# Routed down product in three rounded terms, weights that travel with their rows, and another order of the last sum

### What is the reference?

```python
x = x + tanh(g_ffn[1]) * moe(layernorm(x))

def moe(x):                       # T = 1024 rows, H = 256, E = 8, K = 2, F = 176, FS = 352
    scores = softmax(x @ gate_weight.T)
    topk_w, topk_idx = top_k(scores, K)
    topk_w = topk_w / (sum(topk_w) + 1e-20)
    cw = zeros((T, E)).at[arange(T)[:, None], topk_idx].add(topk_w)
    g = silu(einsum('th,efh->tef', x, w_gate)) * einsum('th,efh->tef', x, w_up)
    expert_out = einsum('tef,ehf->teh', g, w_down)
    y = einsum('te,teh->th', cw, expert_out)
    return y + (silu(x @ sw_gate.T) * (x @ sw_up.T)) @ sw_down.T     # the shared expert
```

### What does the change do?

The routing weight, times the gate, is written into the scattered row itself (so a row has 258 words in place of 257), and is the scale of the copy that takes a block's result out of PSUM. The final sum becomes two wide additions per batch instead of four multiply-adds, reads the stored rows in four loads instead of two, and the last shared tile is added after all of it; the last batch's two tiles are stored by two queues. The down weights and the transposed hidden rows are split in a rounded and a low part as well, so down is six matmuls instead of two. The weight pieces become 19: five beside earlier heads, the others near the last heads and after them, two of them after the scatters. The routing weight's operations stand before the positions in the plan, and the first shared product is planned later.

```diff
@@ -38,14 +38,13 @@
 F2 = F // 2
 BLOCKS = 2 * T // P + E - 1
 SLOTS = 8 * T + (BLOCKS - 2 * T // P) * P
-ROW = DM + 1
+ROW = DM + 2
 XB_GROUPS = [1, 2, 4, 5, 5, 6]
 XB_GROUP = [g for g, n in enumerate(XB_GROUPS) for _ in range(n)]
 NYB = 3
 AHEAD = 5
 FSC = [(0, P), (P, P), (2 * P, FS - 2 * P)]
-WCHUNKS = 11
-EARLY_LOW = 8
+WCHUNKS = 19
 EPS = 1e-5
 MAGIC = 12582912.0
 
@@ -83,20 +82,20 @@
     "f_stat1": 5.9, "f_norm1": 6.15, "f_quant1": 6.5, "a_stat1": 15.48, "a_xn1": 16,
 
     "m_stat": 10.53, "m_xn": 11.7, "m_T": 11.91, "m_route": 12.73, "m_pick": 13.31, "m_mask": 14.3, "m_rank": 15.5, "m_pos": 16.2,
-    "m_weight": 17.3, "m_scatter": 16.8,
+    "m_weight": 15.9, "m_scatter": 16.8,
 
 }
 LAST = 16 * B + 9.4
 AFTER_HEADS = {
     "z_stat": 1.0, "z_xn": 3.0, "z_T": 5.0, "z_table": 4.5, "z_route": 7.0, "z_pick": 8.0, "z_mask": 9.5, "z_rank": 11.5, "z_pos": 13.0, "z_blocks": 14.0,
-    "z_weight": 21.0, "z_scatter": 14.0,
+    "z_weight": 12.0, "z_scatter": 14.0,
 }
 END = 16 * B + 10.2
 SHARED = {
     "s_gate": [-17, 0.2, 6.0, 13.0, 17.5],
     "s_up": [-12, 0.3, 8.0, 13.5, 17.6],
     "s_silu": [-3, 1.5, 9.0, 14.5, 19],
-    "s_mul": [-2.5, 3.5, 11, 17.2, 20],
+    "s_mul": [2.0, 3.5, 11, 17.2, 20],
     "s_T": [2.8, 9.3, 16.0, 19.5, 21.0],
     "s_hid": [3.0, 9.5, 16.1, 19.7, 21.2],
     "s_down": [3.5, 10.0, 16.5, 20.0, 22.0],
@@ -199,8 +198,8 @@
     for j in range(4):
         yield LAST + 0.2 * AFTER_HEADS["z_scatter"] + 0.01 * j, "z_scatter", 4 * (B - 1) + j
     for j in range(WCHUNKS):
-        yield END - 4.1 + 0.25 * j, "w_split", j
-        yield (END - 4.0 + 0.25 * j if j < EARLY_LOW else LAST + 0.2 * (4.5 + 0.1 * j)), "w_low", j
+        yield (END - 9.2 + j if j < 5 else END - 4.1 + 0.2 * (j - 5)), "w_split", j
+        yield (END - 9.05 + j if j < 5 else END - 3.8 + 0.2 * (j - 5) if j < 14 else LAST + 0.2 * ((4.5 if j < 17 else 16) + 0.1 * j)), "w_low", j
     for name, times in SHARED.items():
         for i, us in enumerate(times):
             yield LAST + 0.2 * us, name, i
...
@@ -373,10 +371,20 @@
         xn = [a.rearrange("p (i c) -> p i c", i=2) for a in [stage[:, 4096:4608]] + [work[:, 7424:7936]] * 3]
 
         GUH, GUL = [a.rearrange("p (k e f) -> p k e f", k=2, e=E) for a in (rA[:, 0:5632], elow[:, 0:5632])]
-        DN = [a.rearrange("p (e c) -> p e c", e=E) for a in (eraw[0:F2, 5632:7680], sraw[0:F2, 0:2048])]
+        DNH = [a.rearrange("p (e c) -> p e c", e=E) for a in (rA[0:F2, 5632:7680], stager[0:F2, 2048:4096])]
+        DNL = [a.rearrange("p (e c) -> p e c", e=E) for a in (elow[0:F2, 5632:7680], slow[0:F2, 0:2048])]
         shG = [sraw[:, 2048 + 704 * k:2752 + 704 * k] for k in range(2)]
         shD = sraw[:, 3456:4224].rearrange("p (c o) -> p c o", c=3)
-        weight_chunk = [slice(512 * j, 512 * j + 512) for j in range(WCHUNKS)]
+
+        def weight_chunk(j):
+            c_ = slice(512 * j, 512 * j + 512)
+            if j < 11:
+                return rA[:, c_], eraw[:, c_], elow[:, c_]
+            if j < 15:
+                return rA[0:F2, c_], eraw[0:F2, c_], elow[0:F2, c_]
+            at = 512 * (j - 15)
+            return stager[0:F2, 2048 + at:2560 + at], sraw[0:F2, at:at + 512], slow[0:F2, at:at + 512]
+
         sg = [work[:, 512 * i:512 * i + FS] for i in range(2)]
         hm = [work[:, 1024 + 512 * i:1024 + 512 * i + FS] for i in range(2)]
         yb = [work[:, 2048 + 256 * i:2304 + 256 * i] for i in range(NYB)]
@@ -384,7 +392,7 @@
         xrows = [work[:, 5120 + ROW * i:5120 + ROW * i + ROW] for i in range(10)] + [
             G[:, :, :].rearrange("p h o -> p (h o)")[:, ROW * i:ROW * i + ROW] for i in range(BLOCKS - 10)]
         bxH, bxL = [[stager[:, 512 * i + c:512 * i + c + 256] for i in range(2)] for c in (0, 256)]
-        bh = [stage[0:F2, 1024 + 512 * i:1024 + 512 * i + 256] for i in range(2)]
+        bhH, bhL = [[stager[0:F2, 1024 + 512 * i + c:1024 + 512 * i + c + 256] for i in range(2)] for c in (0, 256)]
         both = eraw[:, 0:4096].rearrange("p (i s c) -> p i s c", i=NT, s=2)
         xms = work[:, 7936:7936 + 4 * ROW].rearrange("p (i s c) -> p i s c", i=2, s=2)
         xms_id = work[:, 7936:7936 + 4 * ROW].bitcast(U32).rearrange("p (i s c) -> p i s c", i=2, s=2)
...
@@ -409,15 +417,20 @@
                      "x2_done prs prv_done G_done G_evac wkh wkl wqh wql "
                      "aln apow axn axT_done axTH axTL piece_done raw_done psq_done pnorm pT_done pT_evac "
                      "sc_done hmax exps hrec pnorm_done PT_done PT_evac U_done U_evac y_done x3_done "
-                     "mln mpow mxn mxT_done mxT_evac rl_done rneg rexp masked rank_done place_done xms_copy scattered blocks_ready "
-                     "wsplit wsplitL s_gate s_up silu_done mul_done hidT_done hid_lo down_done down_evac "
+                     "mln mpow mxn mxT_done mxT_evac rl_done rneg rexp masked weight_done rank_done place_done xms_copy scattered blocks_ready "
+                     "wsplit wsplitL s_gate s_up silu_done mul_done hidT_done hid_hi hid_lo down_done down_evac "
                      "b_xT b_xH b_xL b_gu out_done "
                      + " ".join(f"ld_xb{j}" for j in range(len(XB_GROUPS))) + " " + " ".join(f"stored{j}" for j in range(NYB)) + " "
-                     + "ld_both0 ld_both1"
+                     + "ld_both0 ld_both1 ld_both2 ld_both3"
                      ).split():
             s[name] = sem(name)
         block = ctx.enter_context(nc.Block())
 
+
+        def rows_out(queue, b):
+
+            queue.wait_ge(s["out_done"], b + 1)
+            queue.dma_start(d["out"][b].rearrange("(h p) c -> p h c", p=P), x[:, 2 * b:2 * b + 2, :]).then_inc(s["ld_out"], 16)
 
         @block.sync
         def _(sp):
@@ -473,13 +486,14 @@
             for j in range(NYB):
                 sp.wait_ge(s[f"stored{j}"], 16 * len(range(j, BLOCKS, NYB)))
             sp.wait_ge(s["b_gu"], BLOCKS)
-            for h in range(2):
-                sp.dma_start(both[:, 4 * h:4 * h + 4], d["by_slot"][0:2 * T, :].rearrange("(p i s) c -> p i s c", i=NT, s=2)[:, 4 * h:4 * h + 4]
-                             ).then_inc(s[f"ld_both{h}"], 16)
             for b in range(B):
-                sp.wait_ge(s["out_done"], 2 * b + 2)
-                sp.dma_start(d["out"][b].rearrange("(h p) c -> p h c", p=P), x[:, 2 * b:2 * b + 2, :]).then_inc(s["ld_out"], 16)
-            sp.wait_ge(s["ld_out"], 16 * B)
+                sp.dma_start(both[:, 2 * b:2 * b + 2], d["by_slot"][0:2 * T, :].rearrange("(p i s) c -> p i s c", i=NT, s=2)[:, 2 * b:2 * b + 2]
+                             ).then_inc(s[f"ld_both{b}"], 16)
+            for b in range(B - 1):
+                rows_out(sp, b)
+            sp.wait_ge(s["out_done"], B)
+            sp.dma_start(d["out"][B - 1, 0:P, :], x[:, NT - 2, :]).then_inc(s["ld_out"], 16)
+            sp.wait_ge(s["ld_out"], 16 * (B + 1))
 
 
         def three(pe, out, pairs):
@@ -861,10 +875,9 @@
                     pe.wait_ge(s["blocks_ready"], 1)
                 else:
                     pe.wait_ge(s["down_evac"], AHEAD + k - 1)
-                for c in range(2):
-                    last = pe.matmul(ps[:, 6 + k % 2, 0:DM], bh[k % 2][:, c * P:c * P + P], DN[c][:, bass.ds(e, 1), :],
-                                     start=(c == 0), stop=(c == 1))
-                last.then_inc(s["down_done"], 1)
+                three(pe, ps[:, 6 + k % 2, 0:DM],
+                      [(bhH[k % 2][:, c * P:c * P + P], bhL[k % 2][:, c * P:c * P + P], DNH[c][:, bass.ds(e, 1), :], DNL[c][:, bass.ds(e, 1), :])
+                       for c in range(2)]).then_inc(s["down_done"], 1)
 
             mine = dict(chunk=chunk, B=B_proj, C=C_proj, broadcast=broadcast, nsum=nsum, yT=yT, c_lnT=c_lnT, piece=piece, scores=scores, piece_T=piece_T, probs_T=probs_T, project_out=project_out, values=values,
                         f_xqT=f_xqT, f_up=f_up, f_hT=f_hT, f_down=f_down, G=value_out, a_lnT=a_lnT, m_T=m_T, m_route=m_route,
@@ -1107,10 +1120,13 @@
 
 
             def w_split(j):
-                c_ = weight_chunk[j]
+                high, raw, _ = weight_chunk(j)
                 act.wait_ge(s["piece_done"], 16 * B)
                 act.wait_ge(s["ld_routed"], 32)
-                act.copy(rA[:, c_], eraw[:, c_]).then_inc(s["wsplit"], 1)
+                if j >= 15:
+                    act.wait_ge(s["ld_shared"], 32)
+                    act.wait_ge(s["sc_done"], 14 * GRP)
+                act.copy(high, raw).then_inc(s["wsplit"], 1)
 
             def z_table(_):
                 act.preload_act_table_set("natural_log_exp_and_others")
@@ -1149,11 +1165,18 @@
                     act.wait_ge(s["mul_done"], AHEAD + k - 1)
                 act.activation(sg[k % 2][:, 0:F], ps[:, k % 2, 0:F], ACT.Silu).then_inc(s["silu_done"], 1)
 
+            def b_hH(k):
+                act.wait_ge(s["hidT_done"], AHEAD + k + 1)
+                if k >= 2:
+                    act.wait_ge(s["down_done"], AHEAD + k - 1)
```

(44 more changed lines are left out.)

### What does the profiler show before the change?

The page is one execution under the profiler, slowest core; times in us unless marked ns, Lnnn a source line. Parts: engine busy times, 40 slices in busy tenths (PEclk is TensorE's granted clock), DMA queues, the critical chain, the costliest instruction groups (busy, mean ns, idle before and its releaser), DMA issues.

```text
span 670.5 us, 9544 instructions
## 1 busy us (share of the span) xinstructions
PE 571.7 (85%) x2690; PEld 429.6 (64%) x2690; DVE 486.4 (73%) x1078; ACT 358.0 (53%) x799; POOL 425.1 (63%) x416
## 2 busy tenths in 40 slices
PE   5779778866695788999998979989999998889993
PEld 3444434533353577777777868878887886669982
DVE  4688889979897478786898867987667753534435
ACT  2987876676262483447743458534554457224430
POOL 1087879677394876667766957768876857404440
PEclk9988899987798798999999989999999999989997
DMA  8796011000001000000000000042000220035124
GB/s 293 280 355 206 0 63 57 7 0 1 0 0 32 0 1 0 1 1 1 0 1 9 25 1 1 1 168 74 9 1 1 86 57 1 32 99 148 64 78 166
DMA packets 12922, 38.93 MB, mean 58 GB/s; under 512 B 2720, under 2 KB 9248, under 8 KB 11016
## 3 DMA queue, kind: packets, MB, share of 16 engines
q1 hardware_dynamic: 11000, 33.21, 14.7%
q0 software_dynamic: 1872, 5.12, 2.2%
HBM read 32.15 MB, written 15.51 MB: 71 GB/s over the span
## 4 chain that ended last, share of the span: by engine, by line
PE 39%; DVE 16%; issue 6%; POOL 4%; ACT 3%; SPq 1%; DMA 1%; DVEq 0%; POOLq 0%; ACTq 0%
PE ps L489 9%; PE ps L707 6%; PE ps L732 5%; PE ps L743 4%; DVE hs L1489 3%; PE ps L865 3%; PE ps L719 2%; PE ps L779 2%; PE ps L695 2%; DVE rr L1461 2%; DVE x L1660 1%; DVE stage L1481 1%; ACT work L1092 1%; PE ps L821 1%; DVE stage L1483 1%
## 5 line engine op out<-in xcount | busy, mean ns | idle before, releaser
L1092 ACT ACTIVATE work<-ps,hs,rq 128x256 f32<-128x256 f32 x128 | 71.1, 560 | 112.4 <-DVE hs L1494 112.3
L1707 POOL TENSOR_TENSOR work<-work,bcz 128x512 f32<-128x512 f32 x64 | 81.9, 1288 | 21.7 <-DVE work L1320 21.6
L562 PE MATMUL ps<-work,nwin 128*128 128x512 f32 x128 | 72.7, 652 | 13.2 <-DVE stage L1326 7.1
L1752 POOL TENSOR_TENSOR work<-work 128x512 f32<-128x512 f32 x60 | 62.4, 1040 | 28.4 <-ACT work L1085 27.9
L1489 DVE TENSOR_REDUCE hs<-ps 128x2 f32<-128x512 f32 x64 | 44.0, 688 | 43.4 <-PE ps L707 43.3
L1772 POOL TENSOR_TENSOR work<-work,hs 128x512 f32<-128x512 f32 x64 | 66.7, 1042 | 11.8 <-DVE hs L1499 11.8
L743 PE MATMUL ps<-G,work 128*128 128x256 f32 x256 | 67.3, 386 | 4.1 <-DVE work L1505 4.0
L1085 ACT COPY work<-ps 128x512 f32<-128x512 f32 x64 | 37.7, 589 | 57.1 <-PE ps L489 57.0
L732 PE MATMUL ps<-work,ctxn 128*128 128x256 f32 x256 | 67.6, 387 | 0.0
L707 PE MATMUL ps<-stage 128*128 128x256 f32 x256 | 66.5, 383 | 0.4 <-DVE work L1320 0.4
L489 PE MATMUL ps<-rA,xT 128*128 128x512 f32 x192 | 57.5, 437 | 7.1 <-DVE x L1419 3.2
(11 more groups left out here) (271 smaller groups left out, 1391.8 us busy)
## 6 DMA issues: line engine op xcount, KB each, us to landing
slots<-in_fill SPq DMA_DIRECT2D x8, 1028.0 KB, 18.9
eraw<-in_gu SPq DMA_DIRECT2D x1, 2816.0 KB
stage<-in_w SPq DMA_DIRECT2D x2, 1024.0 KB, 10.0
G<-in_Wo SPq DMA_DIRECT2D x1, 2048.0 KB, 13.0
eraw<-by_slot SPq DMA_DIRECT2D x2, 1024.0 KB, 6.0
G<-slots SPq DMA_DIRECT2D x13, 128.5 KB, 2.6
work<-slots SPq DMA_DIRECT2D x10, 128.5 KB, 2.1
sraw<-in_sh SPq DMA_DIRECT2D x1, 1088.0 KB
```

What stands on the lines that cost most here:

```text
L562: pe.matmul(ps[:, Y_BANK, :], nwin[:, P - CH - CH * jj:2 * P - CH - CH * jj], hC[n % HC], start=(jj == 0), stop=(jj == JT - 1)).then_inc(s ...
L1092: act.activation(Pb[n % 4][:, qt, :], ps[:, n % 2, qt * S:qt * S + S], ACT.Exp, bias=hs[:, n % 4, 2 + qt:3 + qt], scale=rq[:, (n // GRP) % ...
L1707: pool.tensor_tensor(hC[n % HC], hb[n % HB], Cs[hf], ALU.mult).then_inc(s["hc_done"], 1)
L1752: pool.tensor_tensor(psq[p % 2], praw[p % 4], praw[p % 4], ALU.mult).then_inc(s["psq_done"], 1)
```

### How long did it take before?

| | before |
|---|---|
| median of 3 runs | 669.12 us |
| the profiled execution | 672.38 us, span 670.5 us |
| mean granted TensorE clock | 0.951 |
| TensorE matmul busy | 571.7 us, 85% |
| VectorE, ScalarE, GpSimd busy | 486.4, 358.0, 425.1 us |
| TensorE busy from 600 to 650 us | 50 of 50 us |
| VectorE, ScalarE, GpSimd busy in the same 50 us | 22.2, 20.6, 22.1 us |

### What did the forecast say?

Small steps route the last batch, TensorE paces the routed blocks, then VectorE adds the routed rows before the last store. Terms 3 + 3.5 + 0.2 - 0.3 = 6.4 us less gave 662.7 us, range 659.5 to 666.5.

### What happened to the run time?

New time over old: 0.9917, so faster.

| | before | after |
|---|---|---|
| median | 669.24 us (13 executions, 668.18 to 674.66) | 666.05 us (13 executions, 662.44 to 668.83) |
| ratio to before, 95% interval | | 0.9917 (0.9897 to 0.9937) |
| the profiled execution | 672.38 us, span 670.5 us | 665.88 us, span 664.1 us |
| mean granted TensorE clock | 0.951 | 0.949 |

The change is faster by 0.8%, some 5.5 us by the ratio. The single executions of either kernel lie in two groups (668.2 to 669.2 and 671.0 to 674.7 us before, 662.4 to 663.6 and 665.9 to 668.8 us after), and the two medians differ by 3.2 us only because the one before lies in its lower group and the one after in its upper. The means differ by 5.0 us and the fastest executions by 5.7.

A forecast was written before the change was run, and what follows sets the result against it.

The forecast's parts named there:

- The down product by columns: In the routed blocks: six rounded 256-column matmuls take 0.71 us instead of 0.87, saving 3 us over about 20 blocks.
- The end: After the blocks: eight 512-column operations replace sixteen adds of 0.5 us on VectorE, 3.5 us less.
- The extra weight pieces lie in idle time: Eight extra pieces, five before the last heads, fit idle time of ScalarE and GpSimd, costing 0 to 1 us.
- Between the last head and the first block: Moving the first shared product lets the last head's copy go 0.7 us sooner; weight operations give back about 0.5 us.
- The forecast's other side: In the blocks: 0.16 us per matmul whatever its columns, 0.3 us more waiting per block; 673.5 us; slower by over 0.5%: 0.05.

### Why was the prediction right, and where its sum was off?

Forecast was 662.7 us, in a range of 659.5 to 666.5, as a sum of 3 us in the expert blocks, 3.5 us at the end and nothing much in between. Measured were 666.05 us, at the upper edge, and a ratio of 0.9917 (0.9897 to 0.9937) where the sum meant 0.9904. The two large terms were right for the reasons given. That the whole sum came out near is partly luck, as shown below, and so is that the median stayed inside the range: 6 of the 13 executions took more than 666.5 us.

The main cause of the outcome: the rounded down product shortens each expert block that TensorE paces from 2.27 to 2.12 us, 3.1 us in all, and the wide additions at the end take 5.4 us instead of 8.9. To leave out the part before the change, whose length varies by 6 us, the traces are compared from the maximum of the sixth head from the end to the end of the span. This took 135.07 us in the kernel before and 129.35 in the changed one. With the down product alone put back to plain float32 it rose to 132.35 us, with the additions alone put back to narrow ones to 132.76 us. These are 3.00 and 3.41 us, together 6.41, and the whole change won 5.72. So the two parts are more than the gain, and the rest of the change took 0.7 us away. With both put back and the down weights' pieces gone it was 135.02 us. That this is the time of the kernel before is partly luck: the rest of the change won 1.2 us in the last heads there, and a fall of the granted clock, which the changed kernel does not have, cost about 1.5 us.

- **The down product by columns: right.** Six rounded matmuls of 352 columns took 0.97 us, scaled to 256 columns 0.71. Measured: 0.71 to 0.72 us, where four plain records took 0.87. The reason that it is a gain is that TensorE alone fills a block's period, 10 of 10 us busy in every stretch of the loop. ScalarE's added copy (0.37 us) and VectorE's subtraction (0.42) stood beside it without a wait in the chain.
- **The end: right.** VectorE paces it. Halving the count and doubling the width, with an addition for a multiply-add (0.5 us of it by an estimate from single rows), saved 3.50 us there, as the forecast had it from the row of one 512-column operation (0.75 us, an upper bound; these took 0.61 to the next one's start on one line and 0.71 on the other). The loads in four parts and the split last store had little to do with it: with both kept and the additions narrow, all but 0.64 us of the 4.06 us gained in the end and the last store was gone.
- **The extra weight pieces lie in idle time: this step failed.** It was priced at 0 to 1 us from the idle time of ScalarE and GpSimd. They had that time. But GpSimd's subtraction of a piece (1.26 us) holds up an operation of VectorE on two columns, which went from 0.16 us to 1.06 to 1.2 and stands in each head's chain from the scores to the exponentials. Against a kernel with these five subtractions taken off GpSimd and ScalarE's copies left, four head periods were longer by 0.23, 0.44, 0.57 and 0.56 us and the way from the last head's maximum to the last sum by 0.26, 2.06 us in all; without them that operation took 0.16 us again. Further on the subtractions held an operation of the statistics as well (0.42 us instead of 0.17), for 0.23 us more in the routing. Together 2.3 us. Taking the subtractions off still made the kernel only 0.65 us shorter, since the granted clock fell to 0.50 in its routing. The Trainium skill states the first of these in "SBUF — State Buffer", section "Who interferes with whom": a VectorE instruction with two SBUF inputs contends with a GpSimd instruction that reads SBUF, and such contention is an exclusive lock. The trace agrees: the small operation reads hs and rq, both in SBUF, and ended at 543.69 us, where the subtraction ended at 543.67.
- **Between the last head and the first block: the sign was wrong.** Forecast was a gain of 0.2 us, by 0.7 from the product that no longer stands before the last head's copy, less 0.5 for the weight operations. Against the kernel before, with the pieces at their old places, the way to the last sum was 1.22 us shorter (29.04 against 30.26). Of that, 0.66 come from the product's new place, as forecast, and 0.56 from two earlier heads, in which the weight operations no longer stand; this was not forecast. With the eight extra pieces the way was 0.84 us longer. The routing after it took 14.65 us instead of 13.71. Of these 0.94 us, 0.30 go to the five weight operations before the positions, which the forecast had at 0.5. Another 0.41 come from the product's new place, since the first shared tile's transposes and its down product stand before the routing's own steps on TensorE and now started later, and 0.23 are the subtractions' second hold above. At the old pieces the product's move is worth 0.66 less 0.41 us. In the changed kernel it is worth more, because the silu it needs comes late behind the extra pieces: with the product put back before the last head's copy, VectorE waited 4.13 us for it and the whole was 1.88 us longer.
- **The forecast's other side did not come.** A hand-over that adds waiting per block is in no row of the loop, and a rounded matmul does not take 0.16 us whatever its columns: it took 0.12 at 256.

By the traces, then: 3.13 in the blocks + 3.71 at the end + 0.35 in the last store + 0.31 before the first block - 0.84 in the last heads - 0.94 in the routing = 5.72 us, which agrees with the ratio (0.83% of 669.24 is 5.6 us). The forecast's 6.4 had the pieces at 0.3 us where they took 2.3. Of the 2.0 us that this was short, 1.3 were made up by small terms that were not in the sum or were larger than forecast (the last store, the first block, the earlier head, and 0.1 to 0.2 us each in the blocks, at the end and in the weight operations, less the 0.41 of the product in the routing). That was luck. The rest of the distance to the median is spread: the part of the kernel that the change hardly touches took from 531.6 to 537.5 us in eight executions.

### What carries over to other kernels?

Where one engine fills the loop, price a change of its instructions by the columns of a row of the same kind, and check only that the others have room: that gave 0.71 us for a measured 0.71. Idle time of GpSimd is not free while VectorE has a small operation with its inputs in SBUF on the critical chain: ask whose small steps run beside the filler, or put the filler in a stretch where VectorE works from PSUM (its copies from there kept their 0.42 us beside the subtractions) or is not waited for. Compare kernels between the same events of their traces when the untouched part varies by as much as the change is worth, and read the parts of such a sum before believing it: a whole that comes out as expected can hide two terms that cancel.

### What did the runs show of the hardware?

- The granted clock fell to 0.50 for 6.8 us in the middle of the routing in three kernels: those with the changed order of steps in which the five early subtractions on GpSimd were gone. It did not fall there in the others, and not in the kernel before, whose heads have none of these subtractions either. The changed kernel had the same steps with much the same gaps (TensorE busy 1.08 of 2 us just before, against 1.03), and kept 1.00. The fall cost 3.05 us before the first block, half of it given back, since the first blocks wait for rows anyway. A gain just ahead of a thinly used stretch can thus be lost again; each kernel has one trace, and what decides between the two is not in these rows and stays open.
- The kernel before had a shorter fall, from about 594 to 598 us (0.54 and 0.60 in two stretches of 2 us), where it waited for rows in any case, and the kernel with the first product early had one from about 597 to 600 us (0.77, 0.50 and 0.88).
- A VectorE operation on two columns ended within 0.04 us of the GpSimd operation beside it: it took 1.02 to 1.20 us instead of 0.16 with two tensor inputs in SBUF, and 0.42 instead of 0.17 with one.
- VectorE's addition of two 512-column operands from SBUF took 0.68 to 0.69 us, a multiply-add of 256 columns 0.48: twice the width for 1.4 times the time, though the two are not the same kind of operation.
